# Attention: both score matmuls issued as four column tiles of 32 columns

## The chip, the core and the metric

The kernel runs on one core of a Trainium2 chip. A core has TensorE (PE in the profile, with its weight loads listed apart as PEld), VectorE (DVE), ScalarE (ACT), GpSimd (POOL) and SyncE (SP, which issues the DMAs here). The metric is the device time of one execution in microseconds (us). TensorE multiplies a stationary operand, loaded by a weight load, with a moving operand that streams through it, and writes to PSUM, which has eight banks of 128 partitions by 512 float32 numbers here.

## The reference, cut to what matters

The program is two layers of a recurrent model on 2048 tokens of 128 features. The change lies in the attention of the second layer, where the tokens are cut into groups of 128 (16 groups) that are reshaped into 16 slices of 8 features:

```
qm = q.reshape(d_batch * NB_HEADS, q_len, d_head)      # d_head = 8
att = jnp.einsum('nqd,nkd->nqk', qm, km)
att = jax.nn.softmax(att, axis=-1)
...
att_out = jnp.einsum('nqk,nkd->nqd', att + batch_pos, vm)
```

So for each of 16 "heads" (the name of the code for such a group n) there is a 2048 x 2048 matrix of scores, a softmax over its rows, and a product with 2048 x 8 values.

## The kernel before, in words

`attention_phase` goes over the 16 heads, in a loop of 4 turns (`NTURN`) with 4 heads (`HPT`) written out in each. A head has 64 steps, u = 0 to 63 (`NU`). The float32 operands of the scores were split into three bfloat16 parts beforehand, so a score matmul contracts over 72 rows (`ROWS`), or 75 with three rows that carry minus the maximum (`KR`).

Each step makes two score blocks of 128 x 512, with different aims:

- `search` (L970) makes the scores of a **later** head with queries on partitions. DVE takes the largest of each row (`largest`, L1088). Its results go round three PSUM banks (`MR` = 3), so a search waits until DVE has read the block three steps back.
- `scores` (L980) makes the scores of **this** head with keys on partitions and minus the maximum already added. ACT takes the exponential into `prob` (L1071). This too has three banks (`ER` = 3) and runs three steps ahead of ACT.

After every fourth step comes `values` (L1015), the product of four blocks of `prob` with the values. Its stationary operand is 32 columns wide, and the four products go to the four quarters of the partitions of one bank, each as a column tile of its own of the PE array; being float32, each is run as two passes. The text calls these four matmuls, eight in the records, **a quad**, and the time from the start of a quad to the start of the next **a period**: a period holds a quad and four steps, and a head has 16 periods, the whole phase 256.

Now and then a head has further PE work between the steps: `turn_output` (L986, four transposes, once after u = 4 and once after u = 36) turns the sums of the values back, and `turn_maxima` (L975, one transpose, at u = 43, between its search and its scores) turns the maxima. So of the 16 periods of a head two hold turned outputs and one the turned maxima; the text calls the other 13 plain.

PE runs its instructions in the order in which they are written out. The waits are those on semaphores of DVE (before a search) and ACT (before scores).

Of the kernel before, what the change touches and what calls it, by code (L numbers as in the profile page):

```python
# [12 lines left out]
P = 128  # L13
# [21 lines left out]
ROWS = len(PAIRS) * DH  # L35
KR = ROWS + 3
# [35 lines left out]
def hold(engine, held, sem, value):  # L72

    engine.wait_ge(sem, value)
    engine.sem_inc(held, 1)
# [754 lines left out]
def attention_phase(nc, ctx, sb, sem, ps, c, keep):  # L830
# [15 lines left out]
    NU = NC * QB  # L846
    HT = NC // 2
    QUAD = 4
    NV = NU // QUAD
    ER = 3  # L850
    MR = 3
    EB, MB, OB = 0, ER, ER + MR
# [6 lines left out]
    qb, kb, qk_loaded = keep["qb"], keep["kb"], keep["qk_loaded"]  # L859
    prob = sb("prob", [P, RING, QUAD, 512], F32)  # L860
    vh = sb("vh", [P, HPT, NC, VW], F32)
# [13 lines left out]
    def tile_block(t):  # L875

        return divmod(t, QB)

    def item(j, u):

        return (j + 1, u + AHEAD) if u <= LAST else (j + 2, u - LAST - 1)

    def slot_before(j, u, ring):

        here = j * NU + u
        last = here - ring
        if here < ring:
            last = HPT * NU - 1 - (HPT * NU - 1 - here) % ring
        return divmod(last, NU), here < ring

    def pe_names(j):
        names = []
        for u in UR:
# [3 lines left out]
            names.append(f"st{j}.{u+ER}")  # L897
            if u % QUAD == QUAD - 1:
                names.append(f"av{j}.{u//QUAD}")
            names += [f"oT{j}{half}" for half in range(2) if u == FETCH[half] + 2]  # L900
# [32 lines left out]
    def at(steps, name, m, j, k=None, count=NU):  # L933

        if k is not None and k < 0:
            j, k = j - 1, k + count
        name = f"{name}{j % HPT}" + ("" if k is None else f".{k}")
        return steps.now(name, m) if j >= 0 else steps.before(name, m)
# [9 lines left out]
    @block.sync  # L948
    def _(sp):
        sp.wait_ge(first["dve"], 6)  # L950
        load_maxima(sp, 0, 16)
        with sp.Fori(0, NTURN) as m:
            for j in JR:

                sp.wait_ge(pe_s.sem, pe_s.now(f"st{j-1}.{NU-1}", m) if j else pe_s.before(f"st{HPT-1}.{NU-1}", m))
                load_head(sp, keep, m * HPT + (j + 2), (j + 2) % HPT)

                sp.wait_ge(dve_s.sem, at(dve_s, "m3", m, j))
                load_maxima(sp, (j + 1) % HPT, m * (16 * HPT) + 16 * (j + 2))
        for j in JR:  # L960
            sp.wait_ge(max_loaded[j], 16 * NTURN + (16 if j == 0 else 0))
            sp.wait_ge(qk_loaded[j], HEAD_LOADS * (NTURN + (1 if j < 2 else 0)))

    @block.tensor
    def _(pe):
        mm = nc.tensor.matmul

        def search(buf, t, slot):
            f, blk = tile_block(t)
            return mm(ps[:, MB + slot % MR, :], qb[buf][0:ROWS, f * P:(f + 1) * P],  # L970
                      kb[buf][0:ROWS, blk * 512:(blk + 1) * 512], start=True, stop=True)

        def turn_maxima():

            return nc.tensor.transpose(ps[0:NC, OB, 0:P], nmx[:], c["ident"][:])  # L975

        def scores(j, u):
            half, kt, q = u // (NU // 2), u % (NU // 2) // 2, u % 2
            q0 = half * HT * P + q * 512
            return mm(ps[:, EB + (j * NU + u) % ER, :], kb[j][0:KR, kt * P:(kt + 1) * P], qb[j][0:KR, q0:q0 + 512],  # L980
                      start=True, stop=True)

        def turn_output(half):

            for t in range(4):
                ins = nc.tensor.transpose(ps[:, OB + half, t * P:(t + 1) * P], oq[:, half, t * P:(t + 1) * P], c["ident"][:])  # L986
            return ins


        pe.wait_ge(first["dve"], 1)  # L990
        turn_maxima().then_inc(first["pe"], 1)
        for t in range(AHEAD):
            if t >= MR:
                pe.wait_ge(first["dve"], 6 + t - MR + 1)
            search(1, t, t).then_inc(first["pe"], 1)
        pe.wait_ge(max_loaded[0], 16)
        for u in range(ER):
            ins = scores(0, u)
        ins.then_inc(first["pe"], 1)
        pe.wait_ge(first["pe"], 1 + AHEAD + 1)  # L1000
        pe.sem_inc(pe_s.sem, pe_s.credit())

        with pe.Fori(0, NTURN) as m:
            for j in JR:
                def values(v):

                    half = v // (NV // 2)
                    if v % (NV // 2) == 0:

                        pe.wait_ge(dve_s.sem, out_done(half))  # L1010
                    if v == 0:
                        pe.wait_ge(pool_s.sem, at(pool_s, "vh", m, j))
                    for n in range(QUAD):
                        kt = (QUAD * v + n) % (NU // 2) // 2
                        ins = mm(ps[32 * n:32 * n + VW, OB + half, :], vh[:, j, kt, :], prob[:, v % RING, n, :],  # L1015
                                 start=(v % (NV // 2) == 0), stop=(v % (NV // 2) == NV // 2 - 1))
                    ins.then_inc(*pe_s.ends(f"av{j}.{v}"))

                def out_done(half):
                    if half:  # L1020
                        return dve_s.now(f"o{j}1", m)
                    return dve_s.now(f"o{j-1}0", m) if j else dve_s.before(f"o{HPT-1}0", m)

                for u in UR:
                    h, t = item(j, u)
                    if t == 0:

                        pe.wait_ge(qk_loaded[h % HPT], m * HEAD_LOADS + HEAD_LOADS * (1 + h // HPT))

                    (hb, ub), earlier = slot_before(j, u, MR)  # L1030
                    pe.wait_ge(dve_s.sem, (dve_s.before if earlier else dve_s.now)(f"mx{hb}.{ub}", m))
                    search(h % HPT, t, j * NU + u).then_inc(*pe_s.ends(f"mx{j}.{u}"))
                    if u == TURN:
                        pe.wait_ge(dve_s.sem, dve_s.now(f"nmx{j}", m))
                        turn_maxima().then_inc(*pe_s.ends(f"mT{j}"))
                    n = u + ER
                    if n == NU:

                        hold(pe, held, max_loaded[(j + 1) % HPT], m * 16 + 16 * (1 + (j + 1) // HPT))

                    (hb, ub), _ = slot_before((j + n // NU) % HPT, n % NU, ER)
                    pe.wait_ge(act_s.sem, act_s.now(f"e{hb}.{ub}", m))
                    scores((j + n // NU) % HPT, n % NU).then_inc(*pe_s.ends(f"st{j}.{n}"))
                    if u % QUAD == QUAD - 1:

                        values(u // QUAD)
                    for half in range(2):
                        if u == FETCH[half] + 2:
                            pe.wait_ge(act_s.sem, act_s.now(f"oc{j}{half}", m))
                            turn_output(half).then_inc(*pe_s.ends(f"oT{j}{half}"))  # L1050

        pe.wait_ge(last["act"], 1)
        turn_output(1).then_inc(last["pe"], 1)

    @block.scalar
    def _(act):
        def fetch_output(half):

            return nc.scalar.copy(oq[:, half, :], ps[:, OB + half, :])

        act.sem_inc(act_s.sem, act_s.credit())
        with act.Fori(0, NTURN) as m:
            for j in JR:
                for u in UR:
                    if u % QUAD == 0:

                        act.wait_ge(pe_s.sem, at(pe_s, "av", m, j, u // QUAD - RING, NV))

# [3 lines left out]
                    if u == FETCH[0]:  # L1072
                        act.wait_ge(pe_s.sem, pe_s.now(f"av{j}.{NV//2-1}", m))
                        fetch_output(0).then_inc(*act_s.ends(f"oc{j}0"))
                    if u == FETCH[1]:

                        act.wait_ge(pe_s.sem, at(pe_s, "av", m, j, -1, NV))
                        fetch_output(1).then_inc(*act_s.ends(f"oc{j}1"))
# [619 lines left out]
def build(nc, d, out):  # L1698
    with ExitStack() as whole:
# [36 lines left out]
        with ExitStack() as phase:  # L1736
            attention_phase(nc, phase, *allocators(phase), ps, c, keep)
# [35 lines left out]
```

## Time and profile before

| | |
|---|---|
| time, median of 3 runs | 1531.31 us (1531.0, 1531.31, 1535.18) |
| profiled execution, span from first to last instruction | 1530.6 us |
| PE busy in the span | 1292.7 us (84%) |
| DVE busy | 1010.0 us (66%) |
| ACT busy | 734.7 us (48%) |
| attention phase, about 695 us to 1461 us of the span | 766 us |

The profiled execution is known by its span alone, 0.7 us under the median of the runs. The profile counts a matmul as busy from its start to a modelled end, so neighbouring matmuls overlap in it; how fast PE goes is read from the spacing of their starts. The attention phase is half of the span, and the change touches nothing outside it but the first maxima, which are searched just before.

### The profile page before, as it was taken

To read this page: it belongs to the slowest core of one execution; us is meant where nothing else is said; L and a number is where in the kernel's file an instruction comes from. 1 tells how busy PE (TensorE), PEld (TensorE's weight loads), DVE (VectorE), ACT (ScalarE), POOL (GpSimd) and SP (SyncE) were. 2 spreads that over 40 slices of the span, in tenths; PEclk is the share of its full clock that TensorE was granted. 3 is DMA by queue.
4 is the path that set the end of the run, shared out by engine and by line. 5 is a ranking of instruction groups with operands and counts; after the bars stand their busy time and mean duration, and the time that the engine had idled before them with its cause. 6 is when DMAs were issued, how large, how long until landed. Compare 5 with 4: busy or idle time off the path is not lost. (4 is left out here: it accounts for less than half of the span.)

```text
span 1530.6 us, 26187 instructions
## 1 busy us (share of the span) xinstructions
PE 1292.7 (84%) x7318; PEld 664.3 (43%) x7318; DVE 1010.0 (66%) x2059; ACT 734.7 (48%) x1376; POOL 180.6 (12%) x201
## 2 busy tenths in 40 slices
PE   2695895995885388889999999999999999999953
PEld 1583683783773177752333323333233332333332
DVE  4235335325334555567898878988799897998956
ACT  1331431421421111107777777777677776777710
POOL 0201201211211533320000000000000000000023
PEclk9796895885885688888999999999899999999976
DMA  5400100100100400001111011110011011110100
GB/s 104 57 2 0 49 0 0 49 0 0 49 0 0 48 4 0 0 1 16 18 18 13 6 18 18 17 14 5 18 17 17 8 11 18 17 17 6 13 4 28
DMA packets 74569, 26.12 MB, mean 17 GB/s; under 512 B 62067, under 2 KB 73763, under 8 KB 74454
## 3 DMA queue, kind: packets, MB, share of 16 engines
q1 hardware_dynamic: 74454, 24.75, 11.1%
q8 instruction: 53, 0.87, 0.2%
q14 instruction: 62, 0.51, 0.1%
HBM read 19.92 MB, written 4.81 MB: 16 GB/s over the span
## 5 line engine op out<-in xcount | busy, mean ns | idle before, releaser
L1088 DVE TENSOR_REDUCE mxp<-ps 128x1 f32<-128x512 f32 x1048 | 663.1, 681 | 98.8 <-PE ps L970 94.7
L1071 ACT ACTIVATE prob<-ps 128x512 f32<-128x512 f32 x1024 | 534.4, 602 | 198.9 <-PE ps L980 198.8
L970 PE MATMUL ps<-kb,qb 72*128 72x512 bf16 x1048 | 408.5, 390 | 9.9 <-issue 5.8
L980 PE MATMUL ps<-qb,kb 75*128 75x512 bf16 x1027 | 395.2, 385 | 3.0 <-ACT prob L1071 3.0
L1015 PE MATMUL ps<-prob,vh 128*32 128x512 f32 x2048 | 277.0, 613 | 0.0
L970 PEld LDWEIGHTS ps<-kb,qb 72*128 72x128 bf16 x1048 | 102.4, 98 | 349.2 <-DVE mxp L1088 229.6
L980 PEld LDWEIGHTS ps<-qb,kb 75*128 75x128 bf16 x1027 | 101.3, 99 | 83.1 <-ACT prob L1071 10.4
L695 ACT COPY lv<-ps 128x512 f32<-128x512 f32 x96 | 55.9, 585 | 96.4 <-PE ps L359 96.4
L1015 PEld LDWEIGHTS ps<-prob,vh 128*32 128x32 f32 x2048 | 40.5, 108 | 107.9 <-issue 101.1
L542 DVE TENSOR_TENSOR xs<-ps,xs 128x256 f32<-128x256 f32 x96 | 40.1, 423 | 65.3 <-PE ps L359 65.1
L1172 POOL COPY vh<-v_all 128x128 f32 x16 | 4.7, 293 | 589.8 <-PE ps L1015 574.3
L1326 DVE TENSOR_REDUCE mxp<-ps 128x512 f32 x64 | 44.2, 691 | 39.9 <-PE ps L1249 33.6
L359 PE MATMUL ps<-xs,lv 128*128 128x128 f32 x384 | 58.1, 278 | 1.2 <-ACT lv L695 1.2
L1382 POOL TENSOR_TENSOR gate_tm<-bias,dim_mask 128x1920 f32<-128x1920 f32 x16 | 56.3, 3530 | 6.8 <-PE ps L1258 6.2
L1258 PE MATMUL ps<-gate_vpad,gate_tm 128*128 128x128 f32 x416 | 56.8, 274 | 0.0
L1258 PEld LDWEIGHTS ps<-gate_vpad,gate_tm 128*128 128x128 f32 x416 | 55.4, 192 | 1.9
L359 PEld LDWEIGHTS ps<-xs,lv 128*128 128x128 f32 x384 | 50.7, 193 | 2.3 <-DVE xs L542 2.0
L354 PE MATMUL ps<-lv 128*128 128x128 f32 x320 | 51.4, 284 | 0.0
L356 PE MATMUL ps<-lv 128*128 128x128 f32 x320 | 49.6, 278 | 0.0
L354 PEld LDWEIGHTS ps<-lv 128*128 128x128 f32 x320 | 44.4, 195 | 2.6 <-DVE xs L542 0.4
L356 PEld LDWEIGHTS ps<-lv 128*128 128x128 f32 x320 | 43.0, 195 | 0.0
L1356 ACT ACT_TABLE_LOAD x4 | 5.1, 1283 | 67.1 <-PE ps L1282 67.1
(270 smaller groups left out, 1265.2 us busy)
## 6 DMA issues: line engine op xcount, KB each, us to landing
qb<-qk_parts SPq DMA_DIRECT2D x162, 32.0 KB
kb<-qk_parts SPq DMA_DIRECT2D x162, 32.0 KB
qk_parts<-qkparts SPq DMA_DIRECT2D x16, 192.0 KB, 2.8
bias<-rel_table SPq DMA_DIRECT2D x16, 120.0 KB
w1e<-in_ffn_w SPq DMA_DIRECT2D x8, 176.0 KB, 2.9
w3e<-in_ffn_w SPq DMA_DIRECT2D x8, 176.0 KB, 3.0
w2e<-in_ffn_w SPq DMA_DIRECT2D x8, 128.0 KB, 2.8
out<-out_res SPq DMA_DIRECT2D x4, 256.0 KB, 2.5
```

The source lines that it names most:

```text
L354: mm(out[:, s * P:(s + 1) * P], NTr[s], N[s], start=True, stop=True)
L356: mm(out[:, (2 + s) * P:(3 + s) * P], N[s], NTr[s], start=True, stop=True)
L359: ins = mm(solution_bank[i % 2][:, s * P:(s + 1) * P], N[s], xin, start=True, stop=True)
L695: nc.scalar.copy(lv[:, i % 2, (k + 1) % 2].rearrange("p a t -> p (a t)"), power_bank[i % 2][:]).then_inc(*act_s.ends(f"lv{k+1}_{i}"))
L970: return mm(ps[:, MB + slot % MR, :], qb[buf][0:ROWS, f * P:(f + 1) * P], kb[buf][0:ROWS, blk * 512:(blk + 1) * 512], start=True, stop=True)
L980: return mm(ps[:, EB + (j * NU + u) % ER, :], kb[j][0:KR, kt * P:(kt + 1) * P], qb[j][0:KR, q0:q0 + 512], start=True, stop=True)
L1015: ins = mm(ps[32 * n:32 * n + VW, OB + half, :], vh[:, j, kt, :], prob[:, v % RING, n, :], start=(v % (NV // 2) == 0), stop=(v % (NV // 2) ...
L1071: nc.scalar.activation(prob[:, u // QUAD % RING, u % QUAD, :], ps[:, EB + (j * NU + u) % ER, :], ACT.Exp).then_inc(*act_s.ends(f"e{j}.{u}"))
L1088: return v.tensor_reduce(mxp[:, h % 2, f, blk:blk + 1], ps[:, MB + slot % MR, :], AX.X, ALU.max)
L1258: ins = mm(out, tm[:, i % 2, n * NC:(n + 1) * NC, :].rearrange("p c d -> p (c d)"), vals, start=(n == 0), stop=(n == ND - 1))
L1326: v.tensor_reduce(keep["mxp"][:, 0, bass.ds(g * GT + i, 1), k:k + 1], b[6 + k % 2][:], AX.X, ALU.max).then_inc(*dve_s.ends(f"mx{i}.{k}"))
L1382: p_.tensor_tensor(tm[:, i % 2], bias[:, bass.ds(g * GT + i, 1), :].rearrange("p h m -> p (h m)").unsqueeze(2).broadcast_to((P, NM, DH)), ...
```

## The change

Each 128-column score matmul becomes four matmuls with 32 columns of the stationary operand, each written to its own quarter of the partitions. The moving operand (512 columns) is the same for the four and is given to each of them. Semaphore waits stand before the first of the four, and the last one alone raises the semaphore, as in a quad.

```diff
@@ -846,6 +846,8 @@
     NU = NC * QB
     HT = NC // 2
     QUAD = 4
+    COLS = 4
+    CW = P // COLS
     NV = NU // QUAD
     ER = 3
     MR = 3
@@ -967,8 +969,10 @@
 
         def search(buf, t, slot):
             f, blk = tile_block(t)
-            return mm(ps[:, MB + slot % MR, :], qb[buf][0:ROWS, f * P:(f + 1) * P],
-                      kb[buf][0:ROWS, blk * 512:(blk + 1) * 512], start=True, stop=True)
+            for n in range(COLS):
+                ins = mm(ps[CW * n:CW * (n + 1), MB + slot % MR, :], qb[buf][0:ROWS, f * P + CW * n:f * P + CW * (n + 1)],
+                         kb[buf][0:ROWS, blk * 512:(blk + 1) * 512], start=True, stop=True)
+            return ins
 
         def turn_maxima():
 
@@ -977,8 +981,10 @@
         def scores(j, u):
             half, kt, q = u // (NU // 2), u % (NU // 2) // 2, u % 2
             q0 = half * HT * P + q * 512
-            return mm(ps[:, EB + (j * NU + u) % ER, :], kb[j][0:KR, kt * P:(kt + 1) * P], qb[j][0:KR, q0:q0 + 512],
-                      start=True, stop=True)
+            for n in range(COLS):
+                ins = mm(ps[CW * n:CW * (n + 1), EB + (j * NU + u) % ER, :], kb[j][0:KR, kt * P + CW * n:kt * P + CW * (n + 1)],
+                         qb[j][0:KR, q0:q0 + 512], start=True, stop=True)
+            return ins
 
         def turn_output(half):
 
```

In the changed program the line numbers are higher: L970 becomes L973, L980 becomes L985, L1015 becomes L1021, L986 becomes L992 and L975 becomes L979.

On PE, a stretch of the first head of a turn with a quad and the turned output behind it, before (an instruction reads out<-moving,stationary; `ps` is PSUM, `qb` and `kb` the operands of the scores, `prob` the exponentials, `vh` the values, `oq` the sums to be turned; a size is the stationary columns by the moving ones):

```order
L980 MATMUL ps<-qb,kb 128x512
L1010 REGISTER_ALU
L1012 ISA
L1015 MATMUL ps<-prob,vh 32x512 x4
L1031 REGISTER_ALU
L970 MATMUL ps<-kb,qb 128x512
L1042 REGISTER_ALU
L980 MATMUL ps<-qb,kb 128x512
L1049 REGISTER_ALU
L986 MATMUL ps<-ident,oq 128x128 x4
L1031 REGISTER_ALU
L970 MATMUL ps<-kb,qb 128x512
```

The same stretch in the changed program:

```order
L985 MATMUL ps<-qb,kb 32x512 x4
L1016 REGISTER_ALU
L1018 ISA
L1021 MATMUL ps<-prob,vh 32x512 x4
L1037 REGISTER_ALU
L973 MATMUL ps<-kb,qb 32x512 x4
L1048 REGISTER_ALU
L985 MATMUL ps<-qb,kb 32x512 x4
L1055 REGISTER_ALU
L992 MATMUL ps<-ident,oq 128x128 x4
L1037 REGISTER_ALU
L973 MATMUL ps<-kb,qb 32x512 x4
```

Nothing has changed places; every score matmul is now four of 32 columns, of the same shape as those of the quad, while the transposes (128x128) are as they were.

On PE, the turned maxima of that head, before:

```order
L970 MATMUL ps<-kb,qb 128x512
L1034 REGISTER_ALU
L975 MATMUL ps<-ident,nmx 16x128
L1042 REGISTER_ALU
L980 MATMUL ps<-qb,kb 128x512
L1015 MATMUL ps<-prob,vh 32x512 x4
```

and in the changed program:

```order
L973 MATMUL ps<-kb,qb 32x512 x4
L1040 REGISTER_ALU
L979 MATMUL ps<-ident,nmx 16x128
L1048 REGISTER_ALU
L985 MATMUL ps<-qb,kb 32x512 x4
L1021 MATMUL ps<-prob,vh 32x512 x4
```

Here too the order is the same: the one transpose now stands between two groups of four, and the quad behind a group of four.

## Rows read from the trace of the kernel before

**Rows 1.** The page: costliest groups, busy us, mean ns, idle before.
```profile
L970 PE MATMUL ps<-kb,qb 72*128 72x512 bf16 x1048 | 408.5, 390 | 9.9 <-issue 5.8
L980 PE MATMUL ps<-qb,kb 75*128 75x512 bf16 x1027 | 395.2, 385 | 3.0 <-ACT prob L1071 3.0
L1015 PE MATMUL ps<-prob,vh 128*32 128x512 f32 x2048 | 277.0, 613 | 0.0
```

**Rows 2.** Busy time by engine in the attention phase, granted clock behind POOL.
```profile
695.00:1461.00 766.00, 757.25 (x4226) 236.59 (x4224) 669.17 (x1245) 550.66 (x1053) 3.52 (x12) 0.98 0.12 14
```

**Rows 3.** Timeline of PE, one plain period: start us, us, instruction.
```profile
1002.17 1.06 PE L1015 MATMUL ps<-prob,vh 128*32 128x512 f32 x8
1003.17 0.39 PE L970 MATMUL ps<-kb,qb 72*128 72x512 bf16 x1
1003.39 0.38 PE L980 MATMUL ps<-qb,kb 75*128 75x512 bf16 x1
...
1004.71 0.38 PE L980 MATMUL ps<-qb,kb 75*128 75x512 bf16 x1
1005.02 0.64 PE L1015 MATMUL ps<-prob,vh 128*32 128x512 f32 x4
```

**Rows 4.** Timeline of PE: two quads, seven plain periods apart.
```profile
746.76 1.07 PE L1015 MATMUL ps<-prob,vh 128*32 128x512 f32 x8
...
766.68 1.06 PE L1015 MATMUL ps<-prob,vh 128*32 128x512 f32 x8
```

**Rows 5.** Timeline of DVE and ACT in the same period.
```profile
1003.59 2.48 DVE L1088 TENSOR_REDUCE mxp<-ps 128x1 f32<-128x512 f32 x4 [0.36 <-PE ps L970]
1003.81 2.06 ACT L1071 ACTIVATE prob<-ps 128x512 f32<-128x512 f32 x4
```

**Rows 6.** Waits of PE's weight loads in the phase: us, times, longest.
```profile
PEld ps L970 <- DVE mxp L1088: 217.1, 416, 0.8
PEld ps L1015 <- issue: 100.7, 239, 0.8
```

**Rows 7.** Timeline: weight loads of that quad, and its second pass.
```profile
1002.17 0.16 PEld L1015 LDWEIGHTS ps<-prob,vh 128*32 128x32 f32 x8 [0.43 <-issue]
1002.62 0.61 PE L1015 MATMUL ps<-prob,vh 128*32 128x512 f32 x4
```

**Rows 8.** The first quad: its two passes, and the granted clock there.
```profile
695.57 1.93 PE L1015 MATMUL ps<-prob,vh 128*32 128x512 f32 x8
696.42 1.08 PE L1015 MATMUL ps<-prob,vh 128*32 128x512 f32 x4
695.30:696.40 1.10, 1.10 (x5) 0.20 (x8) 0.64 (x1) 0.71 (x2) 0.00 (x0) 0.50 0.69 61
```

**Rows 9.** Timeline of PE, a period with turned output.
```profile
981.81 1.06 PE L1015 MATMUL ps<-prob,vh 128*32 128x512 f32 x8
...
983.03 0.38 PE L980 MATMUL ps<-qb,kb 75*128 75x512 bf16 x1
983.25 0.60 PE L986 MATMUL ps<-ident,oq 128*128 128x128 f32 x4
983.69 0.38 PE L970 MATMUL ps<-kb,qb 72*128 72x512 bf16 x1
...
985.09 0.64 PE L1015 MATMUL ps<-prob,vh 128*32 128x512 f32 x4
```

**Rows 10.** Timeline, the end of a period with turned maxima.
```profile
1011.04 0.39 PE L970 MATMUL ps<-kb,qb 72*128 72x512 bf16 x1 [0.27 <-DVE mxp L1088]
...
1011.27 0.28 PE L975 MATMUL ps<-ident,nmx 128*16 128x128 f32 x1
...
1011.38 0.38 PE L980 MATMUL ps<-qb,kb 75*128 75x512 bf16 x1
1011.69 0.16 PEld L1015 LDWEIGHTS ps<-prob,vh 128*32 128x32 f32 x8 [0.32 <-issue]
```

## The prediction

> **What bounds the kernel now.** I began with the costliest groups and the busy times of the attention phase. The two score matmuls and the values make up nearly all of PE there: 256 quads (2048 records, eight to a quad) and four steps to each [rows 1]. PE is busy for 757 of 766 us, at a granted clock of 0.98 (so at 2.4 GHz, but for short stretches), DVE for 669, ACT for 551 [rows 2]. Busy PE time is modelled, so I went to the timeline of one plain period and read the spacing of starts [rows 3]. The eight score matmuls start 0.22 us apart (1003.17 to 1004.71 is 1.54 for seven). Two places stand out: from the last scores to the quad it is 0.31, and the quad's second pass starts at 1002.62 [rows 7], from where the next search needs 0.55. The period is 0.45 + 0.55 + 1.54 + 0.31 = 2.85 us; over seven plain periods it is 19.92 / 7 = 2.846 [rows 4]. No start in this chain stands idle for a semaphore: DVE does its four blocks in 2.48 and then sits idle 0.36 waiting for PE, ACT does its four in 2.06 [rows 5]. The list of waits blames DVE for most idle time before a search, but that is time of the weight loader, which idles anyway while the matmul before streams [rows 6]. The reader is to see that PE's spacing sets a plain period, and DVE would be next at about 2.48.
>
> **What the change removes: two gaps a quad.** Before the quad 0.31 - 0.22 = 0.09 us is lost. Behind it, the second pass needs 0.427 (below), so 0.55 - 0.427 = 0.12, of which some 0.02 is the stagger of the four tiles and 0.10 the gap; the weight loader shows the quad's wait as "issue", 100.7 us in 239 times, thus no semaphore [rows 6]. Is it the change of the tile's shape, or that of the type from bfloat16 to float32? The transposes of the turned output are float32 too, but 128 columns wide, and start 983.25 - 983.03 = 0.22 behind the scores, with no gap [rows 9]. So it is the shape, and the change takes both gaps out of every quad. The Trainium skill has this as a rule (TensorEngine Tiling, Tiling Modes, under Key Properties): another tiling mode drains TensorE, another tile of the same mode doesn't. The trace agrees, with the 0.09 to 0.10 us that the page has no figure for.
>
> **What it adds to each score matmul.** Four tiles must run side by side, as the quad's do: its eight weight loads lie within 0.16 us, 0.11 of it the duration of one [rows 1, 7], so 0.05 / 7 = 7 ns from one to the next, and 27 for a round of the four. But the quad shows a price. In the first quad, at clock 0.50 (1.2 GHz), the passes start 696.42 - 695.57 = 0.85 us apart [rows 8], which is the streaming of 512 float32 columns at that clock; at clock 1.00 it should be half, 0.427. It is 1002.62 - 1002.17 = 0.45 [rows 3, 7]: some 0.026 more. I read this as one missed round: each tile gets its turn every 27 ns, and a pass that is ready just after its turn waits a round (16 + 1 rounds, 0.453). Bfloat16 streams 512 columns within its spacing of 0.22, by estimate 0.427 / 2 = 0.213, which is 8 rounds; with the same missed round a tile's next matmul comes 0.240 after the last. Bounds for this spacing: 0.22, if nothing is missed (that is today's), and 0.267, if two are. A far upper end is 0.453, if a tile can't stream bfloat16 faster than it does float32. I take 0.240, since the quad is the nearest row. The loads of the next group lie under the streaming, as those of the quad's second pass do.
>
> Plain period after: 2 x 0.453 (first pass to second, second to search) + 8 x 0.240 = 2.826, against 2.846: **-0.020**. The gaps give back 0.19, and 0.02 on each of eight groups takes 0.17 of it away again. There are 13 x 16 = 208 of these: -4.2 us.
>
> **What it moves: the gaps go to the transposes.** These stay 128 wide between groups that are now 32 wide, where before they stood among their like. Turned output today: the period is 985.09 - 981.81 = 3.28, of which the four transposes take 983.69 - 983.25 = 0.44 [rows 9]. After: 2.826 + 0.44 + a gap on each side, 2 x 0.09 = 3.446, **+0.16**; 32 of them, +5.2 us. Turned maxima: this period is held by DVE, for whose release its last search waits [rows 10], so what was gained earlier in it is not kept; behind that search stand the two gaps around the transpose (1011.27, 1011.38), +0.18, less the 0.09 that the gap at its quad gave, and the group before comes some 0.06 later relative to its quad: **+0.16** (between 0.09 and 0.19); 16 of them, +2.6 us. What waits behind a transpose is the next search, and for that DVE, which has its 0.36 of idle time in most periods but extra work in these.
>
> Sum: -4.2 + 5.2 + 2.6 = +3.6 us. Made against the span of 1530.6 it gives 1534; the runs' median lies 0.7 above that span, so **1535 us**, +0.24%. The result hangs on the spacing: each ns of it is worth 256 x 8 ns = 2 us. A measurement of this kernel can tell about 0.3% (4.6 us) from no change.
>
> **Issue.** A period's instructions grow from 32 to 80 (40 loads, 40 matmuls). At the quad's 7 ns for a pair this is hidden; at the far end, the pace of today's whole period (2.85 / 32 = 0.089 each), it would be 7.1 us a period. The quad is the nearer, since today's pace is that of the streaming. The Trainium skill (TensorE: Matmul & The Clock Gate, on decode and dispatch) gives about 62 ns a matmul where the sequencer decodes in its own code. By it a period would take, by estimate, 40 x 62 = 2.48 us of issue, under 2.826, so the sum is the same; no row here shows that pace.
>
> **Rivals.**
> - *No missed round.* Spacing stays 0.22 (in the quad 0.453). Plain: 0.906 + 8 x 0.22 = 2.67, -0.18 x 208 = -37 us, still above DVE's 2.48; turned output 3.28 - 2.67 - 0.62 = about 0; turned maxima, held by DVE, about +1. Time 1494. For it: in the first quad, at 1.2 GHz, there was no extra [rows 8]. Against it: at 2.4 GHz all the others that I read have it.
> - *A second round is lost*, because four loads of bfloat16 and four matmuls have only 0.21 to arrange themselves in, where the quad's had 0.43. Spacing 0.267: 2048 x 0.027 = +55 on the sum, 1590. It decides from about 0.241 on, above which the time is measurably longer. The quad's loads, done 0.16 us after its start, speak against it.
> - *The gap is not removed*, because going from bfloat16 to float32 within 32-column tiles costs it as well. Then 0.19 comes back in 256 periods: +48, 1583. The transposes [rows 9] speak against it.
> - *Not side by side*: bfloat16 tiles stream at the float32 pace, spacing 0.453: 2048 x 0.213 = +436, 1971. The quad's four streams of 4 bytes in 0.427 and these of 2 bytes in 0.213 need the same bytes per ns, which speaks against it.
> - *The change doesn't do what it says* can be left aside: the groups have the shape of the quad's own matmuls.
>
> **How the numbers follow.** Forecast, spacing 0.236 to 0.244 and the gaps moved as said: 1527 to 1544, chance 0.62. No missed round: 0.12. Second round or another loss of that size: 0.11. Gap not removed: 0.08. Not side by side, or issue: 0.07. The range must leave out at most 0.2: it leaves out the first and the last rival, so 1523 to 1592; the forecast's own range is 1527 to 1544. Faster by over 0.3%: 0.12 of the first rival and 0.01 of the forecast. Slower: 0.26 of the others and 0.20 of the forecast, whose middle lies 1 us under that bound. The rest, 0.41, is no change.
>
> **What would show it.** In a plain period four matmuls of 32 columns 7 ns apart, groups 0.24 apart, 0.24 from the last group to the quad and 0.45 from its second pass to the next search; periods of 2.83, 3.45 with turned output; 0.31 from a group to a transpose. "Issue" before the quad gone from the waits, DVE idle about as now. Wrong would be made by groups 0.22 or over 0.25 apart, a gap left at the quad, or none at the transposes (then 8 us less).

## The result and the profile after

The changed kernel takes 1495.57 us (median of 4 runs, 1494.07 to 1496.92) against 1533.24 (1531.0 to 1536.26): a ratio of 0.9751, 95% interval 0.9735 to 0.9768. It is 2.5% faster, where the prediction said 1535 us and a range from 1523. In a second comparison the ratio was 0.9747 (0.9725 to 0.9769). The profiled execution has a span of 1493.8 us, 36.8 less than before.

The first fence is from the page of the changed kernel (costliest groups, as in [rows 1]), the second gives busy times in its attention phase (as in [rows 2]):

```profile
L973 PE MATMUL ps<-kb,qb 72*32 72x512 bf16 x4192 | 423.0, 389 | 19.6 <-issue 10.5
L985 PE MATMUL ps<-qb,kb 75*32 75x512 bf16 x4108 | 411.4, 386 | 3.1 <-ACT prob L1077 3.1
L1021 PE MATMUL ps<-prob,vh 128*32 128x512 f32 x2048 | 269.4, 599 | 0.0
```

```profile
695.00:1426.00 731.00, 712.33 (x10367) 301.38 (x10356) 667.43 (x1246) 554.01 (x1055) 3.56 (x12) 0.98 0.13 16
```

There are four times as many score matmuls, and the phase is 731 us long instead of 766, with nearly the same busy time of DVE and ACT and the same granted clock, 0.98.

Next is PE's timeline of the changed kernel (start us, us, instruction): a quad, the period with turned output behind it, the quad that ends that period, and a quad seven plain periods later.

```profile
1014.34 0.41 PE L985 MATMUL ps<-qb,kb 75*32 75x512 bf16 x4
1014.56 1.06 PE L1021 MATMUL ps<-prob,vh 128*32 128x512 f32 x8
1015.42 0.41 PE L973 MATMUL ps<-kb,qb 72*32 72x512 bf16 x4
1015.64 0.41 PE L985 MATMUL ps<-qb,kb 75*32 75x512 bf16 x4
1015.98 0.66 PE L992 MATMUL ps<-ident,oq 128*128 128x128 f32 x4
1016.57 0.40 PE L973 MATMUL ps<-kb,qb 72*32 72x512 bf16 x4
...
1017.89 0.60 PE L1021 MATMUL ps<-prob,vh 128*32 128x512 f32 x4
...
1036.13 0.60 PE L1021 MATMUL ps<-prob,vh 128*32 128x512 f32 x4
```

Groups of four start 0.22 us after one another, just as the untiled matmuls did, and the quad too starts 0.22 behind the scores (0.31 in [rows 3]). From the quad to the next search it is 0.86 (1.00 in [rows 3]). A plain period is (1036.13 - 1017.89) / 7 = 2.606 us against 2.846 [rows 4], that is 0.24 less. Around the turned output there are gaps now: 0.34 from the scores to the transposes and 0.59 from their start to the next search, against 0.22 and 0.44 [rows 9], and the period is 3.33 against 3.28.

Three lines show one quad of the changed kernel, its weight loads and its second pass:

```profile
1001.18 1.03 PE L1021 MATMUL ps<-prob,vh 128*32 128x512 f32 x8
...
1000.97 0.34 PEld L1021 LDWEIGHTS ps<-prob,vh 128*32 128x32 f32 x8
...
1001.62 0.60 PE L1021 MATMUL ps<-prob,vh 128*32 128x512 f32 x4
```

The loads start at 1000.97, 0.21 ahead of the quad and so under the scores; before, they started with it [rows 7]. And the second pass comes 0.44 after the first (0.431 to 0.434 in the records of 252 of the 256 quads; the other four ran at half clock) instead of 0.453.

### The profile page after: what moved, and what is told of

Its sections match the earlier page's. It is cut to its first block and busy times, and to the rows that moved or that the text cites. A ratio compares the mean times of both kernels' runs of the same rounds, so it can differ in the third digit from the quotient of the medians.

```text
span 1493.8 us, 38637 instructions
## 1 busy us (share of the span) xinstructions
PE 1250.3 (84%) x13543; PEld 729.7 (49%) x13543; DVE 1007.5 (67%) x2059; ACT 737.6 (49%) x1376; POOL 180.8 (12%) x201
## 5 line engine op out<-in xcount | busy, mean ns | idle before, releaser
L973 PE MATMUL ps<-kb,qb 72*32 72x512 bf16 x4192 | 423.0, 389 | 19.6 <-issue 10.5
L985 PE MATMUL ps<-qb,kb 75*32 75x512 bf16 x4108 | 411.4, 386 | 3.1 <-ACT prob L1077 3.1
L1021 PE MATMUL ps<-prob,vh 128*32 128x512 f32 x2048 | 269.4, 599 | 0.0
L973 PEld LDWEIGHTS ps<-kb,qb 72*32 72x32 bf16 x4192 | 115.0, 96 | 232.9 <-DVE mxp L1094 103.1
L985 PEld LDWEIGHTS ps<-qb,kb 75*32 75x32 bf16 x4108 | 115.1, 98 | 149.5 <-ACT prob L1077 66.4
L1021 PEld LDWEIGHTS ps<-prob,vh 128*32 128x32 f32 x2048 | 65.2, 111 | 45.0 <-issue 2.2
```

Of the source, the lines that this page charges most:

```text
L973: ins = mm(ps[CW * n:CW * (n + 1), MB + slot % MR, :], qb[buf][0:ROWS, f * P + CW * n:f * P + CW * (n + 1)], kb[buf][0:ROWS, blk * 512:(bl ...
L985: ins = mm(ps[CW * n:CW * (n + 1), EB + (j * NU + u) % ER, :], kb[j][0:KR, kt * P + CW * n:kt * P + CW * (n + 1)], qb[j][0:KR, q0:q0 + 512 ...
```

## The experiments

**Theory A**: PE pays at each border between two shapes of tile (128 columns, 64, 32), whatever runs there, and a group of four tiles costs no more than one wide matmul. **Theory B**: column tiling as such lets PE run without gaps, whatever the neighbours. The theory of the prediction, a missed round in every group of four, had fallen with the result.

**Half of the change: only the search tiled.** The two lines of `search` as in the change, those of `scores` as before.

```diff
 def scores(j, u):
-    for n in range(COLS):
-        ins = mm(ps[CW * n:CW * (n + 1), EB + (j * NU + u) % ER, :], ...)
-    return ins
+    return mm(ps[:, EB + (j * NU + u) % ER, :], kb[j][0:KR, kt * P:(kt + 1) * P], qb[j][0:KR, q0:q0 + 512], ...)
```

> Only the search is issued as four column tiles, the scores stay 128 columns wide. Theory A (PE pays at each border between tile shapes, and nothing else): a plain period now has eight borders instead of two: 4 x 0.31 from a search to the scores, 3 x 0.31 back, 0.31 from the last scores to the quad, 0.45 between its passes, 0.43 from the second pass to the next search, sum 3.36 us against 2.85; time 1531 + 256 x 0.52, about 1664 us. Theory B (column tiling as such lets PE go from matmul to matmul without gaps, whatever the neighbours): half of the change, half of the gain, about 1513 us. On the 0.45 between the passes of a quad: if it is a matter of the border ahead of the quad it stays 0.453 here, if my missed round were only lifted by tiled neighbours anywhere it is 0.432.

1711.03 to 1772.41 us in four runs (median 1743.78), against 1534.51 of the kernel before on that chip; the mean granted clock of these runs goes from 0.882 down to 0.846, the longest with the lowest. The expected 1664 was too low. PE's timeline of this kernel:

```profile
999.40 1.06 PE L1019 MATMUL ps<-prob,vh 128*32 128x512 f32 x8
1000.29 0.40 PE L973 MATMUL ps<-kb,qb 72*32 72x512 bf16 x4
1000.62 0.39 PE L984 MATMUL ps<-qb,kb 75*128 75x512 bf16 x1
1000.94 0.40 PE L973 MATMUL ps<-kb,qb 72*32 72x512 bf16 x4
...
1002.58 0.39 PE L984 MATMUL ps<-qb,kb 75*128 75x512 bf16 x1
1002.89 1.06 PE L1019 MATMUL ps<-prob,vh 128*32 128x512 f32 x8
```

Each step from search to scores or back takes 0.32 to 0.33 instead of 0.22: a border costs 0.10. The period is 3.49, 0.13 more than the expected 3.36. The profiled execution has a span of 1733.0, 202 us more than before: 256 x 0.64 = 164 are the periods, and the rest lies for the most part in stretches at a lower granted clock (20 of the 256 quads ran at half clock, 5 before). Theory B, with half of the gain, is out. The passes of the quad stayed 0.453 apart here, where there is a border ahead of it.

**The other half: only the scores tiled.**

```diff
 def search(buf, t, slot):
-    for n in range(COLS):
-        ins = mm(ps[CW * n:CW * (n + 1), MB + slot % MR, :], ...)
-    return ins
+    return mm(ps[:, MB + slot % MR, :], qb[buf][0:ROWS, f * P:(f + 1) * P], kb[buf][0:ROWS, blk * 512:(blk + 1) * 512], ...)
```

> Only the scores are issued as four column tiles, the search stays 128 columns wide. Theory A (borders between tile shapes): again eight borders in a plain period, the border of the quad now behind it and none ahead of it: 0.22 from the scores to the quad, 0.43 between its passes, about 0.53 from there to the search, 4 x 0.31 and 3 x 0.31 between the score matmuls, about 3.35 us; time about 1660 us. Theory B (column tiling as such): half of the gain, about 1513 us. The passes of the quad 0.432 apart if the 0.453 of before was a matter of the border ahead of it.

1728.43 to 2059.24 us in four runs (median 1870.26), the shortest at a mean granted clock of 0.868 and the longest at 0.698. The profiled execution is one of the longer ones (1963.04 us, clock 0.742). Busy times of this kernel in two stretches, with the granted clock behind POOL's 0.00, and two quads of PE's timeline:

```profile
900.00:940.00 40.00, 40.00 (x326) 11.05 (x318) 30.81 (x56) 27.46 (x46) 0.00 (x0) 1.00 0.01 2
1200.00:1240.00 40.00, 40.00 (x186) 7.72 (x186) 18.21 (x30) 15.74 (x27) 0.00 (x0) 0.50 0.05 7
```

```profile
899.80 1.03 PE L1019 MATMUL ps<-prob,vh 128*32 128x512 f32 x8
...
903.04 0.40 PE L983 MATMUL ps<-qb,kb 75*32 75x512 bf16 x4
903.27 1.03 PE L1019 MATMUL ps<-prob,vh 128*32 128x512 f32 x8
```

In the first stretch a period is 3.47 us, as theory A has it to within 0.12. Later the profiled execution ran at 1.2 GHz (clock 0.50), with a period of 6.05 (quads at 1213.74 and 1219.79). So all runs are slower, the shortest by 194 us, but how far beyond that is the clock's doing; the borders are read from the first stretch. There the quad stands 0.23 behind the scores, and its passes are 0.433 apart.

**Two tiles of 64 columns instead of four of 32.**

```diff
-    COLS = 4
+    COLS = 2
```

> Both score matmuls as two column tiles of 64 columns instead of four of 32. Theory A (borders between tile shapes): 64 differs from the quad's 32 and from the transposes' 128, so the quad's borders stay as before (plain period 2.85 us) and those at the transposes are added, 3 a head at 0.19 us: 1531 + 9 = 1540 us. Theory B (column tiling as such): the gain of the change or most of it, 1496 to 1513 us.

1550.18 us, ratio 1.0114 (1.007 to 1.0159). PE's timeline around a quad:

```profile
1001.76 0.38 PE L985 MATMUL ps<-qb,kb 75*64 75x512 bf16 x2
1002.07 1.07 PE L1021 MATMUL ps<-prob,vh 128*32 128x512 f32 x8
1003.06 0.41 PE L973 MATMUL ps<-kb,qb 72*64 72x512 bf16 x2
```

The gaps of the quad are those of [rows 3], 0.31 ahead and 0.99 behind its start. So it isn't tiling that closes them but the same shape. It came out 10 us over the expected 1540. Some 3.5 of them are the kernel before, which took 1534.51 here and not 1531; some 3 are the turned outputs, whose period grew by 0.28 (to 3.57), not by the 0.19 that I read off the two gaps; and some 3 are the plain period, 2.86 instead of 2.85.

**No tiles at all.** The kernel before, with one matmul of 128 columns, over one of the four blocks of `prob`, in the place of each quad. It leaves out three quarters of the product with the values.

```diff
-for n in range(QUAD):
-    kt = (QUAD * v + n) % (NU // 2) // 2
-    ins = mm(ps[32 * n:32 * n + VW, OB + half, :], vh[:, j, kt, :], prob[:, v % RING, n, :], ...)
+ins = mm(ps[:, OB + half, :], vh[:, j, 0:QUAD, :].rearrange("p c v -> p (c v)"), prob[:, v % RING, QUAD - 1, :], ...)
```

> The kernel before with its score matmuls untouched; each quad is replaced by one matmul with 128 stationary columns over one of the four blocks, which streams as long as the quad did (two float32 passes of 512 columns) and leaves out three quarters of the product with the values. No column tile is left in the loop. Theory A (borders between tile shapes): all borders are gone, those at the transposes too: plain period 2.61 us, turned output 3.05, so 14 periods a head less 0.238: 1531 - 53 = 1478 us, faster than the change. Theory B (column tiling as such): no change, 1531 us.

1479.45 us, ratio 0.9648 (0.9617 to 0.968). PE's timeline, and the weight load of the second pass:

```profile
1000.37 0.38 PE L980 MATMUL ps<-qb,kb 75*128 75x512 bf16 x1
1000.59 1.02 PE L1013 MATMUL ps<-prob,vh 128*128 128x512 f32 x2
...
1001.45 0.38 PE L970 MATMUL ps<-kb,qb 72*128 72x512 bf16 x1
...
1003.19 0.59 PE L1013 MATMUL ps<-prob,vh 128*128 128x512 f32 x1
...
1000.59 0.19 PEld L1013 LDWEIGHTS ps<-prob,vh 128*128 128x128 f32 x1
```

0.22 into the wide values, 0.86 to the next search, a period of 2.60: the numbers of the change, without a column tile. The kernel is faster than the change by 16 us, 13 of them because the transposes cost nothing extra here (32 x 0.28 for the outputs, 16 x 0.23 for the maxima). This is the strongest evidence for theory A: the whole gain is there as soon as the neighbours have one shape, and either shape will do.

**The mirror: tiled scores and wide values.** The change, with the same edit of the values, which leaves out the same three quarters.

> The mirror of the untiled kernel with wide values: the score matmuls as four column tiles as in the change, and the quad replaced by one matmul of 128 stationary columns (three quarters of the product with the values left out). Theory A (borders): the borders at the quad are back, those at the transposes too, a plain period of 2.85 us or a little less; with the dearer transposes about 1540 to 1550 us, although the score matmuls are those of the change. Theory B (column tiling as such): 1495 us or less.

1611.41 to 1652.21 us in four runs (median 1634.29), at mean granted clocks from 0.854 down to 0.834, against 1533.57 of the kernel before on that chip: slower by 5% or more. PE's timeline, the second pass and its weight load:

```profile
1002.44 0.39 PE L985 MATMUL ps<-qb,kb 75*32 75x512 bf16 x4
1002.76 1.12 PE L1019 MATMUL ps<-prob,vh 128*128 128x512 f32 x2
...
1003.29 0.59 PE L1019 MATMUL ps<-prob,vh 128*128 128x512 f32 x1
...
1003.82 0.40 PE L973 MATMUL ps<-kb,qb 72*32 72x512 bf16 x4
...
1002.87 0.19 PEld L1019 LDWEIGHTS ps<-prob,vh 128*128 128x128 f32 x1
```

The score matmuls are those of the change, and the gaps are back: 0.32 ahead of the values, 0.53 from the second pass to the next search. A plain period is 2.91, and part of the run is at a lower clock (23 of the 256 values at half clock), which the expected 1540 to 1550 did not foresee. New is the 0.53 between the two passes, against 0.43 in the kernel without tiles: behind a border a second pass of 128 columns is late by 0.10, one of 32 columns by 0.02. Its weight load starts 0.11 after the first matmul here, and together with it in the kernel without tiles.

**What is the extra between the passes?** The change, with a needless wait for DVE ahead of each quad.

```diff
+pe.wait_ge(dve_s.sem, dve_s.now(f"mx{j}.{QUAD * v + QUAD - 1}", m))
 for n in range(QUAD):
     kt = (QUAD * v + n) % (NU // 2) // 2
```

> The change, with a wait of PE before each quad for DVE's result of the step just made, so that the quad comes late, after idle PE, but between neighbours of its own shape. It asks why the quad's passes were 0.453 us apart before and are 0.432 in the change. Theory A1 (it belongs to the border between shapes): 0.432 here too. Theory A2 (it belongs to weight loads that were not made under the matmul before, and a border is one cause of that): 0.453 here. Theory of my prediction (a missed round of four tiles): fallen by the change itself, where the passes are 0.432 apart. The time is longer by the wait, some 0.6 to 0.8 us a quad, 1650 to 1700 us.

1861.9 us (one run), well over the expected 1650 to 1700: the wait costs 1.26 us a quad (a period of 3.87 against 2.61), not 0.6 to 0.8, and some 30 of the 256 quads ran at half clock. Timelines of PE and of its weight loads, a late quad between neighbours of its shape, and its second pass:

```profile
800.84 0.16 PEld L1022 LDWEIGHTS ps<-prob,vh 128*32 128x32 f32 x8 [1.55 <-DVE mxp L1095]
...
800.84 1.06 PE L1022 MATMUL ps<-prob,vh 128*32 128x512 f32 x8 [1.06 <-DVE mxp L1095]
801.72 0.40 PE L973 MATMUL ps<-kb,qb 72*32 72x512 bf16 x4
...
801.29 0.61 PE L1022 MATMUL ps<-prob,vh 128*32 128x512 f32 x4
```

No border, and yet the passes are 0.45 apart: theory A2. The extra comes wherever the loads start with the matmul instead of under the one before. Against the 0.432 of early loads it is 0.021 for 32 float32 columns and, in the mirror, 0.101 for 128. The records of the loads fit: where they are late, the first load for the second pass starts 0.027 after the first matmul with 32 columns and 0.107 with 128, four times as much for four times the columns; where they are early, 0.002. A border is one cause of late loads, a late wait another. The search behind the quad follows without a gap (801.72 - 801.29 = 0.43), so the other cost of a border, the 0.09 to 0.10 of idle PE, is not here.

In all of these kernels PE also stands idle ahead of the late quad. Four quads of the last version below have late loads without that, 0.23 behind the scores. One of them, PE first, then its loads:

```profile
784.21 0.50 PE L983 MATMUL ps<-qb,kb 75*32 75x512 bf16 x4
784.44 1.13 PE L1019 MATMUL ps<-prob,vh 128*32 128x512 f32 x8
...
784.43 0.23 PEld L1019 LDWEIGHTS ps<-prob,vh 128*32 128x32 f32 x8
```

By the records, three of its tiles start within 0.013 of their loads, and their passes are 0.453 to 0.454 apart; the fourth starts 0.09 after its load, and there it is 0.432. So it is the loads, tile by tile.

**The border of the turned maxima.** The transpose becomes an ordinary matmul with the identity, in one tile of 32 columns.

```diff
-return nc.tensor.transpose(ps[0:NC, OB, 0:P], nmx[:], c["ident"][:])
+return nc.tensor.matmul(ps[0:NC, OB, 0:P], nmx[:], c["ident"][:], start=True, stop=True)
```

> The change, with the turned maxima as an ordinary matmul with the identity in one column tile of 32 (two float32 passes) instead of a transpose. Theory A (borders between shapes): the spacing from the search to it falls from 0.32 to 0.22 us and from it to the scores there is no gap beyond its second pass; time 1495, 1 or 2 us less, too little to be seen. Theory that the gap there comes from the change of type to float32: 0.32 stays.

1494.77 us (one run). PE's timelines, first the change, then this kernel:

```profile
1041.97 0.40 PE L973 MATMUL ps<-kb,qb 72*32 72x512 bf16 x4 [0.19 <-DVE mxp L1094]
1042.30 0.28 PE L979 MATMUL ps<-ident,nmx 128*16 128x128 f32 x1
1042.50 0.40 PE L985 MATMUL ps<-qb,kb 75*32 75x512 bf16 x4
```

```profile
1040.86 0.40 PE L973 MATMUL ps<-kb,qb 72*32 72x512 bf16 x4 [0.19 <-DVE mxp L1094]
1041.08 0.27 PE L979 MATMUL ps<-ident,nmx 128*16 128x128 f32 x1
1041.09 0.39 PE L985 MATMUL ps<-qb,kb 75*32 75x512 bf16 x3
1041.19 0.27 PE L979 MATMUL ps<-ident,nmx 128*16 128x128 f32 x1
1041.30 0.38 PE L985 MATMUL ps<-qb,kb 75*32 75x512 bf16 x1
```

0.33 becomes 0.22, with the same float32 data: the shape again, not the type. Both records say 128*16, so the shape that counts is the tile in which a matmul runs, not its number of columns; before the change the same transpose of 16 columns stood 0.23 behind a search of 128 without a gap [rows 10]. And three of the four tiles go on with the scores (1041.09) while the fourth is still busy with the maxima and begins them at 1041.30. The tiles run independently. The time is as expected too near to tell: the period with the maxima falls from 3.30 to 2.98 (middle values of the 16 heads), but the two behind it grow by 0.11 each.

**What bounds the change, and a faster version.** First the four splits of the maxima went from DVE to GpSimd, then also the division of the attention's output; this last version has the tiled maxima as well.

```diff
-pool_s = Steps(sem("pool_b"), [f"vh{j}" for j in JR])
+pool_s = Steps(sem("pool_b"), sum(([f"vh{j}"] + [f"m{k}{j}" for k in range(4)] for j in JR), []))
...
+cut = [lambda: g.tensor_copy(nms[:, 0, :], nmT[:]),
+       lambda: g.tensor_tensor(nmr[:], nmT[:], nms[:, 0, :], ALU.subtract),
...
```

> The change, with the four small operations that split the turned maxima moved from DVE to GpSimd (which only copies values otherwise). In the change DVE needs 2.48 us of a plain period of 2.61, so it is nearly the bound, and the periods with the maxima (3.30 and 2.94 us) are held by it. If so, the period of 2.94 falls to 2.61 and 16 x 0.33 = 5 us go: 1490 us. Against: if GpSimd is so slow that the maxima land late at the end of a head, PE waits there, and the time is that of the change or longer.

> The change itself, again, beside the next two on the same chip: 0.975 of the kernel before.

> The change with the four splits on GpSimd, again, to set it against the change on the same chip: 0.969 of the kernel before, 5 to 7 us under the change, since the period of 2.94 us is 2.61 in it.

> Three things together: the splits on GpSimd, the turned maxima as a matmul in one 32-column tile (no border), and the division of the attention's output by its sums on GpSimd too, so that DVE only reads PSUM in it. If DVE's extra work holds the period with the turned maxima (3.29 us with the splits on GpSimd alone), that period falls to 2.83 to 2.95, about 6 us in 16 heads: 1483 us, 0.965 of the kernel before. If the borders' idle PE is all that is left, only 1 or 2 us go.

The splits on GpSimd: 1488.82 us, ratio 0.9691 (0.9665 to 0.9717), and again 1488.76, 0.9709 (0.9681 to 0.9736). The change beside that second one: 1496.5, 0.9747 (0.9725 to 0.9769). The last version: 1483.27 us, 0.9668 (0.9645 to 0.9692), 13 us under the change on the same chip. Quads in PE's timeline of that version, from one that ends a period with turned output; the first period holds the turned maxima:

```profile
1033.89 1.03 PE L1019 MATMUL ps<-prob,vh 128*32 128x512 f32 x8
1036.54 1.24 PE L1019 MATMUL ps<-prob,vh 128*32 128x512 f32 x8
1039.26 1.14 PE L1019 MATMUL ps<-prob,vh 128*32 128x512 f32 x8
1041.87 1.14 PE L1019 MATMUL ps<-prob,vh 128*32 128x512 f32 x8
```

The three periods are 2.65, 2.72 and 2.61 us; in the change they are 3.30, 2.61 and 2.94, and with only the splits moved 3.29, 2.61 and 2.61. So DVE held the period of 2.94 in the change. The 3.30 fell further than the expected 2.83 to 2.95, but only with three things done together: the border of the maxima has a part in it, as the kernel with the tiled maxima alone shows, and what the division adds was not separated.

## Why the prediction was wrong, point by point

**What bounds the kernel**: right. PE's spacing set a plain period, and what PE was given back there came out whole, 2.846 to 2.607, which is still above the 2.48 of DVE [rows 5].

**What the change removes**: right in kind, the gaps at the border of shapes, shown by the kernel without tiles. It was undersized, 0.19 for a measured 0.24. Of these, 0.09 lay ahead of the quad, about 0.12 behind its second pass (from there to the next search 0.545 before and 0.428 now, where I had left 0.453), and 0.02 between its passes, which I had not counted as the border's at all.

**What it adds to each score matmul: the step that failed.** I took the 0.026 between the passes of the quad for "one missed round" of four tiles and put it on each of 2048 groups, 45 us of the sum. The groups are 0.218 apart; nothing is added. The late quad and the mirror show what it was (0.021 against the 0.432 now measured): weight loads that had not been made under the matmul before, because of the border. The 27 ns that I read as a round of the four tiles are the time after which the loads of the second pass start when they are late. (The 0.11 of one load, from which I worked them out, stands in neither of the rows that I named; the records have 0.106 to 0.109.) What I carried over to the new matmuls was thus a part of what the change takes away. The first quad, without the extra at 1.2 GHz [rows 8], was the sign against it, which I had given to a rival. It was a real one: at half clock the late passes before are 0.855 apart and the early ones of the change 0.853 or 0.854. Why 32 columns show no extra at that clock stays open; 128 columns do, with 1.015 in the mirror against 0.853 without tiles.

**What it moves**: right in place, undersized; the gaps went to the transposes. Turned output: the period went from 3.284 to 3.32 or 3.33, +0.04 against the new plain period's -0.24, so its borders cost 0.28 and not 0.18. Turned maxima: by the starts of the 256 quads, the middle value of the 16 heads went from 3.07 to 3.30, +0.23 against +0.16. A further period of each head, in which DVE splits the maxima, went from 2.92 to 2.94: DVE held it, so nothing was gained there. I had counted it among the 13 plain ones.

**The sum with what was measured.** Twelve plain periods a head: 192 x -0.239 = -45.9. Turned output 32 x 0.04 = +1.3, turned maxima 16 x 0.23 = +3.6, the period with the splits 16 x 0.02 = +0.3. The whole, from first to last quad, is -36.1, so +4.6 is left. It lies where the loop of four heads turns, for which the prediction had no term: the last period of a turn is 7.9 to 8.0 us long against 5.9 to 6.1 (a part of it comes back in the first period behind). These are the first searches behind one such turn, before and in the change:

```profile
884.75 0.39 PE L970 MATMUL ps<-kb,qb 72*128 72x512 bf16 x1 [1.97 <-issue]
876.96 0.62 PE L973 MATMUL ps<-kb,qb 72*32 72x512 bf16 x4 [3.48 <-issue]
```

PE sits idle 1.5 us longer, and the four steps behind it are 0.43 apart from nearly the first on, so at half clock. There are twice as many instructions to fetch (the page counts 105 packets in the instruction queue q8, 53 before). That the fetch is the cause is not shown.

**The rivals.** "No missed round" came true with its 1494, but for a part by luck: its plain period of 2.67 was too dear by 0.06, some 13 us over 208 periods, and about as much was missing elsewhere (the period with the splits, the one with the maxima, which was too cheap by 0.17, and the turn of the loop). I gave it 0.12, since I weighed one unexplained number of the quad above its absence in the first quad. "The gap is not removed" is refuted by the 0.22 ahead of each quad, "a second round" and "not side by side" by the 0.218 of the groups. Issue of 80 instructions a period did not bind: the kernel without tiles, with 20, has the same plain period of 2.607.

## What to carry to other kernels

Read what stands on both sides of a gap on PE: where a tile of one width met one of another, 0.09 to 0.12 us was lost on each side here and the next weight load was late as well, so bring the neighbours to one shape, the one that occurs most often, and count what then stands alone (here the transposes of the output, 0.28 us a time). Do it for all of the neighbours or for none: each half of this change alone made the kernel slower, by 176 us or more in every run. A number from a place with a border is not a property of the instruction; before carrying it over, look for the same instruction away from the border.

## What was unexpected of the hardware

- Four tiles of 32 columns over the same 512 moving columns take the 0.218 us of one matmul of 128 columns, and the starts of the four lie 3 to 4 ns apart where their loads were made early, 7 ns where not.
- Column tiles run on independently: with the maxima in one tile, the other three begin the scores 0.21 us before it (1041.09 and 1041.30).
- Kernels with many borders also lost clock. In the change 4 of the 256 quads ran at half clock, each the first of a turn of the loop, where PE had stood idle; with the search alone tiled it was 20 and with the scores alone tiled 109, in stretches that begin at the same places and go on for up to 64 quads. From 1200 to 1240 us that kernel was granted 0.50, though PE's records show it busy for all 40 us.
